# Splitting the second layer's messages in a PSUM bank, with ScalarE rounding the middle part

**Profile.** How to read it: one execution, slowest core, us unless ns; L and a number is a source line. 1 busy time by engine, 2 the same in 40 slices (tenths; PEclk the granted TensorE clock), 3 DMA queues, 4 the chain that set the end, 5 groups by cost and what they waited for, 6 DMA issues and landing times.

```text
span 4091.6 us, 89768 instructions
## 1 busy us (share of the span) xinstructions
PE 3381.3 (83%) x23178; PEld 1949.7 (48%) x23178; DVE 3469.3 (85%) x5246; ACT 2178.4 (53%) x6573; POOL 2970.7 (73%) x3111
## 2 busy tenths in 40 slices
PE   4777777777777777777459999999999999999995
PEld 3444444444444444444225555555555555555553
DVE  7888888888888888888749998989889888888897
ACT  3555555555555555555335566555555555555553
POOL 5777777777777777777377777777777777777772
PEclk7888888888888888888779999999999999999998
DMA  3111111111111111111222222222222222222221
GB/s 108 32 33 32 33 31 33 35 32 33 31 33 31 33 35 32 33 32 33 29 41 44 48 44 43 43 43 43 48 44 44 43 43 43 43 43 43 43 47 23
DMA packets 232980, 161.82 MB, mean 40 GB/s; under 512 B 137809, under 2 KB 206834, under 8 KB 232306
## 3 DMA queue, kind: packets, MB, share of 16 engines
q0 software_dynamic: 99328, 51.05, 8.7%
q1 hardware_dynamic: 97810, 91.24, 8.6%
q10 hardware_dynamic: 35650, 17.88, 1.6%
HBM read 148.95 MB, written 10.43 MB: 39 GB/s over the span
## 4 chain that ended last, share of the span: by engine, by line
POOL 59%; issue 24%; PE 8%; DVE 5%; DMA 2%; POOLq 1%; DVEq 0%; SPq 0%; ACT 0%; ACTq 0%
POOL rows L419 59%; PE red L748 4%; PE wps L735 2%; DVE prod L1044 1%; PE wps L728 1%; DMA src<-in_src 1%; DVE prod L1038 1%; DMA rows<-x_rows,src 1%; DMA rows<-in_x,src 1%; POOLq L424 0%; DVE q L1095 0%; PE acc L762 0%; DVEq L1123 0%; DMA x_rows<-table 0%; DVE q L1105 0%
## 5 line engine op out<-in xcount | busy, mean ns | idle before, releaser
L419 POOL DMA_INDIRECT rows<-x_rows,src x1552 | 1492.7, 962 | 545.8 <-issue 537.4
L419 POOL DMA_INDIRECT rows<-in_x,src x1552 | 1477.2, 952 | 488.1 <-issue 477.4
L748 PE MATMUL red<-prod,ident 128*128 128x336 f32 (+1 forms) x4704 | 1507.9, 475 | 0.0
L748 PEld LDWEIGHTS red<-prod,ident 128*128 128x128 f32 x4704 | 890.6, 195 | 631.8 <-issue 190.3
L728 PE MATMUL wps<-bias_parts,ones 64*128 64x448 bf16 (+1 forms) x2352 | 475.4, 401 | 626.7 <-DVE prod L1038 456.1
L1044 DVE TENSOR_TENSOR prod<-wps,q 128x896 f32<-128x896 f32 x784 | 835.0, 1082 | 184.2 <-PE wps L735 172.4
L554 ACT ACTIVATE gap<-iota,slot_plan 128x128 bf16<-128x128 f32 x3136 | 935.7, 387 | 7.0
L735 PE MATMUL wps<-w_sb,hidden 64*128 64x448 f32 (+1 forms) x3920 | 747.5, 476 | 0.0
L572 ACT ACTIVATE sums<-red 128x336 f32<-128x336 f32 (+1 forms) x294 | 136.0, 463 | 1119.0 <-PE red L748 1117.3
L728 PEld LDWEIGHTS wps<-bias_parts,ones 64*128 64x128 bf16 x2352 | 115.0, 94 | 1150.2 <-DVE prod L1038 568.0
L1053 DVE TENSOR_REDUCE sums<-prod 128x384 f32<-128x3072 f32 (+1 forms) x196 | 524.3, 2675 | 0.1
(11 more groups left out here) (126 smaller groups left out, 3205.1 us busy)
## 6 DMA issues: line engine op xcount, KB each, us to landing
mlp<-in_dist SPq DMA_DIRECT2D x196, 256.0 KB
fetched<-in_x SPq DMA_DIRECT2D x2048, 0.1 KB
fetched<-x_rows SPq DMA_DIRECT2D x2048, 0.1 KB
mlp<-in_feat SPq DMA_DIRECT2D x98, 256.0 KB
rows<-in_x,src POOLq DMA_INDIRECT x1552
rows<-x_rows,src POOLq DMA_INDIRECT x1552
frames<-frame ACTq DMA_DIRECT2D x49, 144.0 KB
geo<-frames ACTq DMA_DIRECT2D x98, 72.0 KB
```

The lines of the kernel that those rows point to most:

```text
L419: nc.gpsimd.indirect_dma_start(out=rows[z][:, t, :], out_offset=None, in_=table_rows, in_offset=bass.IndirectOffsetOnAxis(ap=src_sb[z][:, ...
L748: ins = nc.tensor.matmul(red[:, bank * 512:bank * 512 + cols], ident[:], pr[:, i, :, a:b, :], start=(i == 0), stop=(i == MUL - 1))
```

**Starting point.**

| | us | share of the span |
|---|---|---|
| median of 3 runs (4095.56 to 4098.63) | 4096.56 | |
| profiled execution, its own time | 4093.39 | |
| its span | 4091.6 | |
| TensorE (PE) busy | 3381.3 | 83% |
| VectorE (DVE) busy | 3469.3 | 85% |
| ScalarE (ACT) busy | 2178.4 | 53% |
| GpSimd (POOL) busy | 2970.7 | 73% |
| granted TensorE clock, mean | | 0.905 |

**Computes.**

```python
R = jax.nn.relu(abs_distances[:, None] @ w1 + b1) @ w2 + b2
Fj = features[src]
...
acc = acc + _NORM[i] * jnp.einsum('euv,ef,evi,ofi->euo', Rb[..., k], Yf, Fb, C)
...
out = out.at[dst].add(msg)
...
x = _layernorm(x + _L0_gnn_ref(...), axis=-1)
x = _layernorm(x + _L1_gnn_ref(...), axis=-1)
```

**Patch.** Only the second layer's order and places change. ScalarE copies the message into a PSUM bank (`acc`, which the second layer's scatter no longer uses); VectorE subtracts the upper half in place there; ScalarE rounds what is left to bf16, as the middle part, into SBUF; VectorE subtracts that and writes the last part. Both subtractions come later in VectorE's order. The scatter of the second layer sums into the free columns of the bank that holds the tile sums of the second half, so the scatter and those sums wait for each other's copies.

```diff
@@ -176,6 +176,9 @@
         hps = psum("hps", [P, SET])
         acc = psum("acc", [P, 512])
         red = psum("red", [P, 2 * 512])
+        red_end = 512 + (PE_SUMS[1][1][1] - PE_SUMS[1][1][0]) * PATHS[1] * MUL
+        acc_of = (acc[:, 0:GROUPS * FEAT], red[:, red_end:red_end + GROUPS * FEAT])
+        cut_ps = acc[:].rearrange("p (t f) -> p t f", t=TILES)
         geo_ps = [[bank[:, z * TILES * GEO[n]:(z + 1) * TILES * GEO[n]] for z in range(RING)]
                   for n, bank in enumerate((red[:, 512:1024], hps))]
 
@@ -241,6 +244,8 @@
                 self.messages_ready = ring("messages_ready")
                 self.rest_ready = ring("rest_ready")
                 self.parts_ready = ring("parts_ready")
+                self.message_copied = ring("message_copied")
+                self.middle_ready = ring("middle_ready")
                 self.onehot_ready = ring("onehot_ready")
                 self.scattered = ring("scattered")
                 self.windows_split = ring("windows_split")
@@ -258,6 +263,10 @@
         def upper(ap):
 
             return ap.bitcast(BF16)[:, :, 1::2]
+
+        def middle(z):
+
+            return rest[z][:].bitcast(BF16)[:, :, 0:FEAT]
 
         def products(n):
 
@@ -573,6 +582,19 @@
                                      red[:, bank * 512:bank * 512 + cols].rearrange("p (h t c) -> p h t c", h=2 - n, t=b - a),
                                      ACT.Copy).then_inc(s.sums_copied[z], 1)
 
+            def copy_message(z, r):
+
+                s = layers[1]
+                act.wait_ge(s.messages_ready[z], r + 1)
+                act.wait_ge(s.parts_ready[1 - z], r + z)
+                nc.scalar.activation(cut_ps, msg[z][:], ACT.Copy).then_inc(s.message_copied[z], 1)
+
+            def copy_middle(z, r):
+
+                s = layers[1]
+                act.wait_ge(s.rest_ready[z], r + 1)
+                nc.scalar.activation(middle(z), cut_ps, ACT.Copy).then_inc(s.middle_ready[z], 1)
+
             def split_windows(n, z, r):
 
                 s = layers[n]
@@ -580,7 +602,7 @@
                 for g in range(GROUPS):
                     for w in range(2):
                         ins = nc.scalar.activation(split[z][:, g, w * FEAT:(w + 1) * FEAT],
-                                                   acc[:, g * FEAT:(g + 1) * FEAT], ACT.Identity,
+                                                   acc_of[n][:, g * FEAT:(g + 1) * FEAT], ACT.Identity,
                                                    scale=plan_sb[z][:, TILES + g * 2 + w:TILES + g * 2 + w + 1])
                 ins.then_inc(s.windows_split[z], 1)
 
@@ -617,9 +639,11 @@
                             hide(n, z, r + 1, 0)
                             copy_geo(n, z, r + 1)
                             hide(n, z, r + 1, 1)
+                        copy_message(z, r)
                         if not tail:
                             copy_sums(n, z1, r1, 0)
                             one_hots(n, z1, steps)
+                        copy_middle(z, r)
                         if not last:
                             copy_rows(n, i + 1, z, r + 1)
                         if not tail:
@@ -744,22 +768,26 @@
                 pr = products(n)
                 pe.wait_ge(s.weights_used[z], r * HALVES[n] + -(-b // HALF_TILES[n]))
                 pe.wait_ge(s.sums_copied[1 - z], (r + z) * BANKS[n] - (BANKS[n] - 1 - bank))
+                if n == 1 and bank == 1:
+                    pe.wait_ge(s.windows_split[z], r)
                 for i in range(MUL):
                     ins = nc.tensor.matmul(red[:, bank * 512:bank * 512 + cols], ident[:], pr[:, i, :, a:b, :],
                                            start=(i == 0), stop=(i == MUL - 1))
                 ins.then_inc(s.products_summed[z], 1)
 
-            def scatter(n, z, r):
+            def scatter(n, z, r, tail=False):
 
                 s = layers[n]
                 pe.wait_ge(s.onehot_ready[z], r + 1)
                 pe.wait_ge(s.parts_ready[z], r + 1)
                 pe.wait_ge(s.windows_split[1 - z], r + z)
-                cut = (upper(msg[z][:]), upper(rest[z][:]), last_part[z][:])
+                if n == 1:
+                    pe.wait_ge(s.sums_copied[1 - z], (r + z) * BANKS[1] + (0 if tail else BANKS[1]))
+                cut = (upper(msg[z][:]), upper(rest[z][:]) if n == 0 else middle(z), last_part[z][:])
                 for t in range(TILES):
                     g, tg = divmod(t, GROUP_TILES)
                     for part in range(3):
-                        ins = nc.tensor.matmul(acc[:, g * FEAT:(g + 1) * FEAT], onehot[z][:, t, :],
+                        ins = nc.tensor.matmul(acc_of[n][:, g * FEAT:(g + 1) * FEAT], onehot[z][:, t, :],
                                                cut[part][:, t, :], start=(tg == 0 and part == 0),
                                                stop=(tg == GROUP_TILES - 1 and part == 2))
                 ins.then_inc(s.scattered[z], 1)
@@ -770,7 +798,7 @@
                 def body(z, r, last):
                     z1, r1 = next_chunk(z, r)
                     if last and z == RING - 1:
-                        scatter(n, z, r)
+                        scatter(n, z, r, True)
                         return
                     if n == 0:
                         weigh(n, z1, r1, range(2, H))
@@ -1055,15 +1083,24 @@
             def cut_message(n, z, r):
 
                 s = layers[n]
-                dve.wait_ge(s.messages_ready[z], r + 1)
-                nc.vector.tensor_tensor(rest[z][:], msg[z][:], upper(msg[z][:]), ALU.subtract).then_inc(s.rest_ready[z], 1)
+                if n == 0:
+                    dve.wait_ge(s.messages_ready[z], r + 1)
+                    whole, left = msg[z][:], rest[z][:]
+                else:
+                    dve.wait_ge(s.message_copied[z], r + 1)
+                    whole, left = cut_ps, cut_ps
+                nc.vector.tensor_tensor(left, whole, upper(msg[z][:]), ALU.subtract).then_inc(s.rest_ready[z], 1)
 
             def cut_rest(n, z, r):
 
                 s = layers[n]
-                dve.wait_ge(s.rest_ready[z], r + 1)
-                nc.vector.tensor_tensor(last_part[z][:], rest[z][:], upper(rest[z][:]), ALU.subtract
-                                        ).then_inc(s.parts_ready[z], 1)
+                if n == 0:
+                    dve.wait_ge(s.rest_ready[z], r + 1)
+                    left, part = rest[z][:], upper(rest[z][:])
+                else:
+                    dve.wait_ge(s.middle_ready[z], r + 1)
+                    left, part = cut_ps, middle(z)
+                nc.vector.tensor_tensor(last_part[z][:], left, part, ALU.subtract).then_inc(s.parts_ready[z], 1)
 
             def project(n, i, z, r, st):
 
@@ -1221,16 +1258,16 @@
                                         ).then_inc(s.messages_ready[z], 1)
                 dve.wait_ge(s.windows_split[z1], r + z)
                 add_window(0, cols, z1, st)
-                cut_message(1, z, r)
                 add_window(1, cols, z1, st)
                 if not tail:
                     multiply(1, z1, r1, 5)
-                cut_rest(1, z, r)
+                cut_message(1, z, r)
                 add_window(2, cols, z1, st)
                 if not tail:
                     multiply(1, z1, r1, 6)
                 if not last:
                     projected = project(1, i + 1, z, r + 1, st)
+                cut_rest(1, z, r)
                 add_window(3, cols, z1, st)
                 if not last:
                     st.need(projected)
```

**Predicted.** GpSimd's gathers bound the second layer, the VectorE and TensorE loop close behind; 0.55 less 0.30 us slack, 0.25 a chunk over 98 chunks, 25 us, cut to 16 for less variable waits: 4112 us, range 4084 to 4140.

**Outcome.** Change in run time: +0.33%.

The kernel after takes 4110.61 us (median of 10 runs, 4109.29 to 4111.99), the kernel before 4097.21 us (median of 10, measured beside it): ratio 1.0033, 95% interval 1.0023 to 1.0043. The change costs 13.4 us.

A forecast was written before the change was run, and what follows sets the result against it.

The forecast's parts named there:

- That GpSimd's gathers set the pace before, with VectorE close behind: Second layer: GpSimd issues gathers almost without pause, 1410.8 us busy in 1900; the VectorE and TensorE loop is only slightly faster.
- 0.5 to 0.6 us more in VectorE's loop for each chunk: First subtraction, moved behind the sixth product: of its 0.68 us, 0.5 to 0.6 us a chunk counts as real.
- 0.30 us of that covered by slack: VectorE's wait for gathered rows, 28.1 us over 94 chunks: 0.30 us a chunk that the change may use up.
- The chunk of 20.2 us: Second layer's time per chunk before the change, taken as 1900 us over 94 chunks.
- The plain product of 0.25 us and 98 chunks, 25 us: Second layer: 0.55 us added less 0.30 us of slack, 0.25 us a chunk, over 98 chunks a 25 us loss.
- rows would be waited for less variably: VectorE's waits for gathered rows: less variation should take off some of the 25 us, leaving 16 us more.
- ScalarE's two copies cost nothing: ScalarE's two copies of 512 columns, 0.6 us each, cost nothing, given 416.1 us idle before one row alone.
- The scatter's new waits are on copies made earlier: Second layer's scatter and tile sums: their new waits are on copies made earlier; no time added to the sum.
- The counter-case: GpSimd's gathers undelayed by PSUM subtractions, compute loop with more slack: a fifth of a microsecond a chunk back, about 4078 us.
- a subtraction of 128x512 on VectorE takes the same with an operand in PSUM: VectorE's two subtractions, about 0.68 us each a chunk, were expected to have no other price with an operand in PSUM.

**Why the prediction was right.**

The main cause of the 13.4 us that the change costs is the place of the first subtraction in VectorE's order. Before, its 0.68 us ran in a stretch in which VectorE waited for TensorE in any case; the change puts it behind that wait, where VectorE has work up to the next chunk. With this order alone, and the split in SBUF as before, the kernel took 4109.96 us against 4094.40; with the whole change, but the first subtraction back in the wait, it took 4077.65.

- **That GpSimd's gathers set the pace before, with VectorE close behind: right.** Once GpSimd's lead from the layer's start was used up, VectorE waited for rows 28.1 us in 1900, and the chain that ended last was GpSimd's gathers for 59% of the span. After the change VectorE waits for none there, and in the second layer that chain is TensorE's and VectorE's.
- **0.5 to 0.6 us more in VectorE's loop for each chunk: right.** The loop's own pace, while no row is waited for, went from 39.27 to 40.31 us for two chunks, 0.52 us each, and VectorE's wait for the sixth product's weights grew from 1.50 to 1.88 us, as was said. Why 0.52 of the subtraction's 0.68 us count, and not all of it, is not shown.
- **0.30 us of that covered by slack: nearly right.** The mean chunk before took 19.99 us, over an own pace of 39.27 / 2 = 19.63, so the slack was 0.36 us; 0.52 less 0.36 is the 0.16 us a chunk that the projections' starts show (1955.9 to 1971.7 us over 97 steps). The wait for rows showed a little too little of it: in a chunk with a late row VectorE's wait for TensorE was longer as well (2.44 us, against 1.50 where no row was late). The chunk of 20.2 us is a little long, since the window of 1900 us goes on behind the last projection. The plain product of 0.25 us and 98 chunks, 25 us, was too much. It was cut to 16 us on the ground that rows would be waited for less variably, which gave no size: that this meets the 16 us of the projections, and nearly the 13.4 of the medians, is in part luck.
- **ScalarE's two copies cost nothing: right in this order.** They took 578 and 597 ns (0.6 forecast). The kernel with the order alone, without them, is as slow as the kernel with them. With the first subtraction back in the wait they do cost something: it waits there for the first copy, 134.8 us in all, ScalarE's work lies on the chain that ended last, and the loop takes 39.59 us for two chunks instead of 39.27. Idle time ahead of one of ScalarE's rows, 416.1 us, didn't tell when a copy would land.
- **The scatter's new waits are on copies made earlier: right.** With the scatter alone moved the ratio to the kernel before was 1.0001 (0.9992 to 1.0011). The second subtraction's later place alone is worth nothing either (0.9998).
- **The counter-case, gathers no longer delayed by subtractions in PSUM, about 4078 us: its mechanism is real, its condition wasn't met.** A gather that began while VectorE subtracted two SBUF operands took up to 1.47 us; with one operand in PSUM it took 0.94, and the mean fell from 962 to 950 ns, 19 us over 1552 gathers. GpSimd got them, but the change's order makes VectorE's loop the longer one, so they were not seen in the time. With the first subtraction back in the wait they were: 4077.65 us. Putting the split of that kernel back in SBUF, with all else the same, brought 967 ns a gather and 4101.98 us; 1552 times the 17 ns is 26 us, against ratios of 0.9961 and 1.0024, 0.0063 of 4094 or 26 us.

The Trainium skill, page "SBUF — State Buffer", section "Who interferes with whom", says that a VectorE instruction with two inputs in SBUF contends with a GpSimd instruction that reads SBUF, and one with at most one SBUF input, outside the modes that take two ports, doesn't; the traces agree, at 1.33 against 0.94 us for a gather. The same section of the Trainium skill holds that such an instruction didn't stall DMA issue in an earlier probe; these gathers, which take their row numbers from SBUF, were delayed, and the measurement decides.

So the change holds a gain and a loss that don't add: the shorter gathers were worth 17 us once the order let them show, and the order cost 16 us with the old gathers and 33 us with the shorter ones. The gain is on GpSimd, the loss on VectorE, and the time follows the slower of the two.

**What to carry to other kernels.**

When two loops run nearly level, an engine's wait is room for work: see what stands just ahead of a wait before moving it behind, since it becomes time of the loop at once. Judge a relief of the engine that sets the pace by what the next loop leaves of it, and mend both in one step. Where GpSimd issues gathers back to back, look for ones longer than the rest and for what VectorE runs as they begin; two operands in SBUF are worth avoiding there.

**What the runs showed of the hardware that was not expected.**

Not only the subtractions lengthen gathers. In the kernel before, 64 of the 1466 gathers that began between 2160 and 4060 us took over 1.1 us: 57 began inside a subtraction and 7 inside the addition that makes the message of the tile sums, which also reads both inputs from SBUF. Of those that began inside a product, a projection or a reduction, each with at most one input in SBUF, or while VectorE was idle, none took over 0.97 us. In the kernel after 26 still took over 1.1 us, all of them in that addition, so its mean of 950 ns is above the 944 ns of an undisturbed gather. By these 6 ns and 1552 gathers I estimate that about 9 us of GpSimd's time are left to gain.

As the prediction expected, a subtraction of 128x512 on VectorE takes the same with an operand in PSUM (689 and 681 ns) as with both in SBUF (683 and 689 ns in the kernel before), so these operands could move to PSUM, to spare GpSimd, at no price on VectorE's side. ScalarE's copy of a message is a little quicker into PSUM than into SBUF (578 against 615 ns).
